# A four-layer graph network on one core: the second graph's gathered tiles folded and used one place later

**Profiler page.** How to read it: one execution, slowest core, us unless ns; L and a number is a source line. 1 busy time by engine, 2 the same in 40 slices (tenths; PEclk the granted TensorE clock), 3 DMA queues, 4 the chain that set the end, 5 groups by cost and what they waited for, 6 DMA issues and landing times. The chain is left out here.

```text
span 2547.9 us, 44023 instructions
## 1 busy us (share of the span) xinstructions
PE 2217.5 (87%) x13454; PEld 1089.3 (43%) x13454; DVE 2001.0 (79%) x6179; ACT 1253.9 (49%) x1587; POOL 1528.6 (60%) x1534
## 2 busy tenths in 40 slices
PE   5864488989999898979999898989999998989898
PEld 2432363335533563326533563336532563336422
DVE  7886378888888889878888889888888778745663
ACT  6423133674357633674457633673357523572255
POOL 4777776757675777757675776757675776000000
PEclk9986689999999999999999999999999999999999
DMA  6684368546784467545784468545873458110100
GB/s 149 106 109 77 66 76 106 75 113 76 104 94 114 82 76 108 86 103 72 105 94 115 81 75 108 83 105 75 110 97 89 57 51 112 11 58 1 34 18 9
DMA packets 119831, 208.85 MB, mean 82 GB/s; under 512 B 40594, under 2 KB 66324, under 8 KB 119588
## 3 DMA queue, kind: packets, MB, share of 16 engines
q0 software_dynamic: 48800, 100.04, 39.0%
q1 hardware_dynamic: 60804, 71.56, 9.3%
q10 hardware_dynamic: 9984, 34.35, 4.2%
HBM read 171.84 MB, written 8.39 MB: 71 GB/s over the span
## 5 line engine op out<-in xcount | busy, mean ns | idle before, releaser
L500 POOL DMA_INDIRECT rows<-hscr,idx x1525 | 1527.4, 1002 | 642.7 <-issue 509.6
L1347 ACT ACTIVATE U<-ps 128x1024 f32<-128x1024 f32 x512 | 522.0, 1024 | 347.3 <-PE ps L1915 335.5
L924 DVE CUSTOM_DVE_ANT_0 junk<-ps,mb 128x512 bf16<-128x512 f32 x768 | 510.7, 691 | 126.9 <-PE ps L1889 120.4
L1913 PE MATMUL ps<-U 99*128 99x512 bf16 x1024 | 390.5, 381 | 11.7 <-ACT U L1333 7.0
L1915 PE MATMUL ps<-mT,identbig 128*128 128x512 fp8e4 x1024 | 389.1, 380 | 0.0
L1889 PE MATMUL ps<-U 96*128 96x512 bf16 x768 | 292.7, 381 | 20.6 <-DVE mxp L924 9.0
L1926 PE MATMUL ps<-U,vaug 128*17 128x512 f32 x2048 | 270.3, 600 | 37.9 <-ACT U L1347 37.2
L1793 PEld LDWEIGHTS ps<-haug,U 128*128 128x128 f32 x2048 | 271.2, 206 | 3.6
L1793 PE MATMUL ps<-haug,U 128*128 128x131 f32 x2048 | 272.7, 292 | 0.0
L1716 PE MATMUL ps<-identb,onesb 128*128 128x512 bf16 (+1 forms) x1176 | 267.7, 367 | 0.0
L837 DVE SCALAR_TENSOR_TENSOR U<-U,dcs,ps 128x1024 f32<-128x1024 f32 x128 | 163.3, 1277 | 93.6 <-PE ps L1835 84.6
(11 more groups left out here) (226 smaller groups left out, 3011.8 us busy)
## 6 DMA issues: line engine op xcount, KB each, us to landing
adjk<-in_adj SPq DMA_DIRECT2D x64, 512.0 KB
adjm<-in_adj ACTq DMA_DIRECT2D x64, 512.0 KB
rows<-hscr,idx POOLq DMA_INDIRECT x1525
U<-parts SPq DMA_DIRECT2D x744, 32.0 KB
x<-in_x SPq DMA_DIRECT2D x8, 512.0 KB, 4.9
hscr<-hA SPq DMA_DIRECT2D x8, 512.0 KB
out_x<-U SPq DMA_DIRECT2D x8, 512.0 KB
U<-ones SPq DMA_DIRECT2D x64, 6.0 KB
```

Of the source, the lines that this page charges most:

```text
L500: pool.indirect_dma_start(out=rows[:, t % 2, k * C:(k + 1) * C], out_offset=None, in_=hscr[par][:, :], in_offset=bass.IndirectOffsetOnAxis ...
L924: V.tensor_tensor_reduce(out=junk[:, n * HALF:(n + 1) * HALF], in0=ps[:, MXB + n, :], in1=mb[:, t, n * HALF:(n + 1) * HALF], scale=1.0, sc ...
L1347: A.activation(PT3[:, n % 2, 2 * m:2 * m + 2, :], ps[:, 2 * m:2 * m + 2, :], ACT.Exp).then_inc(p_ready.sem, 1)
L1913: M(o, stackk[0:KS, h, k * P:(k + 1) * P], stackq[0:KS, h, ih * HALF:(ih + 1) * HALF], start=True, stop=False)
```

**Starting point.**

| | before |
|---|---|
| time, median of 3 runs | 2539.98 us (2539.09 to 2541.7) |
| profiled execution: time, span | 2549.75 us, 2547.9 us |
| TensorE matmul busy | 2217.5 us (87%) |
| VectorE busy | 2001.0 us (79%) |
| ScalarE busy | 1253.9 us (49%) |
| GpSimd busy | 1528.6 us (60%), all but 1.2 us of it 1525 gathers |
| VectorE's waits for gathered rows, 150 to 560 us | 41.9 us in 3 waits |

**Computes.**

```python
# layer 1 (A): the first S=25 neighbours of each node, elementwise maximum of their rows
scores = where(A != 0, -arange(N), -inf); vals, idx = top_k(scores, 25)
agg = X[idx].max over the 25 (a missing one is -inf; maximum with 0 where degree <= 25)
out = relu(concat([X, agg]) @ W0 + b0)
# layers 2 and 3: additive attention, masked by adj
h = x @ W; e = act(h @ a_src + (h @ a_dst).T); out = softmax(where(adj, e, -BIG)) @ h   (elu in layer 2)
# layer 4: 8 heads of dot-product attention over the same mask, D = 16
out = softmax(where(adj, q k^T / 4, -inf)) @ v @ Wo.T + bo
```

**Modification.** For graph 0's stage alone (`late` is 1 there and 0 elsewhere), each gathered tile t of graph 1 is folded, transposed, multiplied and added one place later than before: tile 1 where tile 2 stood, tile 2 inside the second attention layer, tile 3 where tile 4 stood, and so on; tile 7 stands after the last head maxima, and the fold of graph 2's tile 0 moves behind `normalise`. In `first`, graph 1's lists of tiles 4 and 5 are made after the fold of graph 0's tile 6, and those of tiles 6 and 7 after the last fold and the first norm; their last two rounds are made inside graph 0's first attention layer.

```diff
 # VectorE, stages
+                late = 1 if is_first(g) else 0
                     elif jt == 1:
-                        if is_first(g):
-                            beside(fold_rows, 1, 0)
                         ahead(stats_A, par)
                     elif jt == 2:
-                        if is_first(g):
-                            beside(fold_rows, 1, 1)
-                        else:
-                            beside(lists, 3, 1 - par, ROUNDS + 2, ROUNDS + 4)
+                        beside(lists, 3, 1 - par, ROUNDS + 2, ROUNDS + 4)
                     elif jt == 3:
                         beside(finish_rows, 0, 1 - par)
-                        if is_first(g):
-                            beside(fold_rows, 1, 2)
-                        else:
-                            beside(lists, 3, 1 - par, ROUNDS + 4)
+                        beside(lists, 3, 1 - par, ROUNDS + 4)
                         ahead(scales_A)
                     elif jt == 4:
-                        beside(fold_rows, 2, 0)
+                        beside(fold_rows, 2 - late, 0)
...
                 def beside_second(jt):
-                    if jt == 1:
+                    if jt == 1 and not late:
                         beside(finish_rows, 2, 1 - par)
+                    if late and jt in (3, 5, 7):
+                        beside(fold_rows, 2, (jt - 3) // 2)
...
-                beside(reduce_rows, 3)
+                if not late:
+                    beside(reduce_rows, 3)
                 beside(finish_rows, 1, 1 - par)
...
-                beside(reduce_rows, 4)
-                beside(finish_rows, 3, 1 - par)
+                beside(reduce_rows, 4 - late)
+                beside(finish_rows, 3 - late, 1 - par)
...
                 ahead(lists, 1, par, 4)
-                ahead(lists, 2, par)
-                ahead(reduce_rows, 0)
-                ahead(make_key, 7, ABANK)
-                beside(norm_rows_B, 0)
-                ahead(lists, 3, par, 0, ROUNDS + 2)
-                normalise(g)
+                if late:
+                    beside(reduce_rows, T - 1)
+                    ahead(lists, 2, par)
+                    ahead(make_key, 7, ABANK)
+                    beside(finish_rows, T - 1, 1 - par)
+                    beside(norm_rows_B, 0)
+                    ahead(lists, 3, par, 0, ROUNDS + 2)
+                    normalise(g)
+                    ahead(reduce_rows, 0)
+                else:
...
                 ahead(reduce_rows, 1)
 # VectorE, first
                 pair(n, 1, 1)
-                pair(n, 2, 1)
                 reduce_rows(a, 2 * PICKED)
                 finish_rows(a, 2 * PICKED, 0)
-                pair(n, 3, 1)
+                pair(n, 2, 1)
                 reduce_rows(a, T - 1)
                 finish_rows(a, T - 1, 0)
                 mark_empties(a, 0)
                 norm_rows_B(a, 0)
+                make_key(n, T - 2, MXB)
+                make_key(n, T - 1, MXB + 1)
+                lists(n, 3, 1, 0, ROUNDS + 2)
 # TensorE, last group of heads
+                    if slot == 28 and late:
+                        beside(agg_T, T - 1, n, T)
+                    if slot == 36 and late:
+                        beside(agg_out, T - 1)
```

More of the change, by code:

```diff
@@ L979, in beside_first @@
                     elif jt == 1:
-                        if is_first(g):
-                            beside(fold_rows, 1, 0)
                         ahead(stats_A, par)
                     elif jt == 2:
-                        if is_first(g):
-                            beside(fold_rows, 1, 1)
-                        else:
-                            beside(lists, 3, 1 - par, ROUNDS + 2, ROUNDS + 4)
+                        beside(lists, 3, 1 - par, ROUNDS + 2, ROUNDS + 4)
                     elif jt == 3:
                         beside(finish_rows, 0, 1 - par)
-                        if is_first(g):
-                            beside(fold_rows, 1, 2)
-                        else:
-                            beside(lists, 3, 1 - par, ROUNDS + 4)
+                        beside(lists, 3, 1 - par, ROUNDS + 4)
                         ahead(scales_A)
                     elif jt == 4:
-                        beside(fold_rows, 2, 0)
+                        beside(fold_rows, 2 - late, 0)
                     elif jt == 5:
-                        beside(fold_rows, 2, 1)
+                        beside(fold_rows, 2 - late, 1)
                     elif jt == 6:
@@ L1001, in beside_first @@
                     else:
-                        beside(fold_rows, 2, 2)
+                        beside(fold_rows, 2 - late, 2)
                 def beside_second(jt):
-                    if jt == 1:
+                    if jt == 1 and not late:
                         beside(finish_rows, 2, 1 - par)
+                    if late and jt in (3, 5, 7):
+                        beside(fold_rows, 2, (jt - 3) // 2)
                     if jt == 5:
@@ L1039, in stages @@
                 head_max(g, 0, lambda: None)
-                beside(finish_rows, 4, 1 - par)
-                beside(reduce_rows, 5)
-                head_max(g, 1, lambda: beside(finish_rows, 5, 1 - par))
+                beside(finish_rows, 4 - late, 1 - par)
+                beside(reduce_rows, 5 - late)
+                head_max(g, 1, lambda: beside(finish_rows, 5 - late, 1 - par))
                 ahead(lists, 1, par, 2, 4)
                 ahead(make_key, 4, ABANK)
-                beside(reduce_rows, 6)
-                head_max(g, 2, lambda: beside(finish_rows, 6, 1 - par))
+                beside(reduce_rows, 6 - late)
+                head_max(g, 2, lambda: beside(finish_rows, 6 - late, 1 - par))
                 ahead(make_key, 5, ABANK)
-                beside(reduce_rows, 7)
-                head_max(g, 3, lambda: beside(finish_rows, 7, 1 - par))
+                beside(reduce_rows, 7 - late)
+                head_max(g, 3, lambda: beside(finish_rows, 7 - late, 1 - par))
                 ahead(make_key, 6, ABANK)
                 ahead(lists, 1, par, 4)
-                ahead(lists, 2, par)
-                ahead(reduce_rows, 0)
-                ahead(make_key, 7, ABANK)
-                beside(norm_rows_B, 0)
-                ahead(lists, 3, par, 0, ROUNDS + 2)
-                normalise(g)
+                if late:
[8 more added lines that the diff above has]
+                else:
+                    ahead(lists, 2, par)
+                    ahead(reduce_rows, 0)
+                    ahead(make_key, 7, ABANK)
+                    beside(norm_rows_B, 0)
+                    ahead(lists, 3, par, 0, ROUNDS + 2)
+                    normalise(g)
                 ahead(reduce_rows, 1)
@@ L1409, in stages @@
                 add_rows_evac(g, 1)
-                beside(evac_agg, 2)
+                late = 1 if is_first(g) else 0
+                if not late:
+                    beside(evac_agg, 2)
                 add_exp(g, 1, bits_second)
-                beside(evac_agg, 3)
+                beside(evac_agg, 3 - late)
                 apply_high(g, 2)
@@ L1417, in stages @@
                 beside(load_mask, 1)
-                beside(evac_agg, 4)
+                beside(evac_agg, 4 - late)
                 beside(empties_row, MXB + 1)
@@ L1423, in bits_heads @@
                     if half == 3:
-                        beside(evac_agg, t + 1)
+                        beside(evac_agg, t + 1 - late)
                     if half == 6:
@@ L1445, in masks @@
                 def masks(half):
+                    if half == 12 and late:
+                        beside(evac_agg, T - 1)
                     if half == 0:
@@ L1982, in stages @@
                     mask_T(g, 2)
+                    pe.wait_ge(key_made.sem, key_made.of(a, T))
                     add_rows(g, 0)
@@ L2001, in listed @@
                             beside(agg_out, 0)
+                    elif jt == -1 and late:
+                        pe.wait_ge(abank_dve.sem, abank_dve.of(a, 2))
                     elif jt == -1:
@@ L2004, in listed @@
                     if jt == 4 - 2 * q:
-                        ahead(word_T_beside, 2 * q, a, 2 * q + 1)
+                        ahead(word_T_beside, 2 * q, a, 2 * q + 1 - (late and q))
                     if jt == 5 - q:
@@ L2008, in listed @@
                     if jt == 6:
-                        ahead(word_T_beside, 2 * q + 1, a, 2 * q + 1)
+                        ahead(word_T_beside, 2 * q + 1, a, 2 * q + 1 - (late and q))
                     if jt == T:
@@ L2015, in empties @@
                     erow_T(a, MXB + 1)
-                    agg_out(a, 4)
+                    agg_out(a, 4 - late)
                 add_attend(g, 0, lambda jt: listed(0, jt))
@@ L2026, in stages @@
                 add_colsum(g)
-                beside(agg_T, 2)
+                if not late:
+                    beside(agg_T, 2)
                 add_attend(g, 1, lambda jt: listed(1, jt))
-                beside(agg_T, 3, n, 4)
-                beside(agg_out, 3)
```

(18 more changed lines are left out.)

**Outcome.** About level: a run takes 0.4% less time than it did.

The change takes 2529.65 us (median of 6 runs, 2526.99 to 2531.62), the kernel before beside it 2538.99 us (2536.57 to 2541.7): 9.3 us less, ratio 0.996, 95% interval 0.9948 to 0.9972. Run again on another occasion beside the kernel before, it gave 0.9949 (0.9932 to 0.9965).

What follows compares the result with a forecast made beforehand. The prediction took GpSimd's chain of gathers, not TensorE or VectorE, as the limit where the change acts. A gain of 23 us less 1 to 4, about 21 us, gave 2519 us, range 2506 to 2534.

Steps and rivals of the forecast that it cites:

- the limit: Graph 0's stage: GpSimd's gathers, about 31 us a tile, land graph 1's tiles 1 to 3 at 265.6, 300.5, 334.7 us.
- the first half: Graph 0's stage: tile 1 holds VectorE until 265.6 us, after five logits tiles; first attention layer ends near 281, not 316.
- The start itself: Start of graph 0's stage: the fold at 213.62 us, the norm and graph 0's layers come about 12 us earlier.
- the buffer of graph 1's tile 2: Graph 0's second layer: freed near 344 us, GpSimd stands once; last gather lands near 541 us, leaving a 23 us gain.
- 23 less 1 to 4: Change from graph 0's stage to graph 1's: 23 us gain less 1 to 4 us given back, about 21 us.
- some 3 us at tile 3: After graph 0's normalise: tile 3 of graph 2 may be met some 3 us early.
- The other side: End of graph 0's heads: graph 1's last tile delays normalise, losing all 37 us and more; 2548 us; slower 0.07.
- the 37: Graph 0's heads: without the waits for tiles 2 and 3 of graph 1, they run about 37 us earlier.

Runs made afterwards that it cites:

- before again: The kernel before the change, unchanged, profiled a second time: its profiled execution took 2541.22 us.

**Why the prediction was right in its direction, and twice as large as the gain.**

**The main cause.** The kernel is faster because VectorE no longer stands in mid-layer for gathered rows in graph 0's stage: it waited 41.9 us for three tiles there before, and 10.2 us for one with the change. The change has two parts, and the folds are the one that pays. With the folds moved alone the kernel's ratio to before was 0.9929 (0.9905 to 0.9952); with the lists moved alone 1.0001 (0.9989 to 1.0013). New waits take part of it back: over the whole program VectorE still waits 27.4 us for rows, 6.9 of them for graph 0's last tile, ahead of the stage. The gain stays small because the end of the stretch is set by GpSimd's chain of gathers, which the change delays at one place: with the change GpSimd stood 7.39 us for the buffer of graph 2's tile 0, and VectorE then waited 4.81 and 5.54 us for graph 2's tiles 2 and 3. With that fold alone put ahead again the kernel took 0.9916 of the time before, instead of 0.996 and, repeated, 0.9949.

**Right: the limit and the first half.** The prediction said that graph 1's tile 1 lands at 265.6 us whatever VectorE does, and would hold it up after five logits tiles, and that the first attention layer would end near 281 us. Measured: the fold of tile 1 at 266.17 us after a wait of 10.19 us and five logits tiles, and VectorE's reciprocals behind the first layer from 281.3 us instead of 316.5. That an earlier start is only waited away follows from it, and the lists alone, at a ratio of 1.0001, show it. The start itself came 9.9 us earlier and not 12, as VectorE now met the rows of graph 0's last tile too early and waited 6.89 us.

**Wrong, but to the good: the buffer of graph 1's tile 2.** The prediction had that tile's fold end near 344 us, GpSimd stand for it, and graph 2's tile 1 land near 541 us, so that only 23 us of the lead could reach graph 1's stage. The fold ended at 332.35 us (332.06 and 0.29), GpSimd stood 3.61 us, and tile 1 of graph 2 was folded at 532.61 us without a wait. The lead at the first residual addition inside graph 1's stage was 32.4 us.

**The step that failed: what graph 1's stage gives back, "23 less 1 to 4".** The prediction allowed 1 to 4 us for what graph 1's stage gives back. It gave back 15.7 us: 10.35 us in the two waits for rows, and nearly all of the other 5.4 us in VectorE's longer waits for TensorE. TensorE ran slower there: between the folds of graph 2's tiles 2 and 3 its granted clock was 0.84 where it had been 1.00, with 11 us near its lower level of 1.2 GHz (0.53), and the same work took 33.1 us instead of 24.3. The prediction saw the fold of graph 2's tile 0 move behind `normalise` and counted two folds of VectorE's work there and some 3 us at tile 3. The fold's cost was another: it frees the buffer that the gather of graph 2's tile 2 needs. It ended at 532.7 us, and GpSimd had been free since 526 us. Before, GpSimd waited 16.55 us for this same fold, but with slack behind it. When that one fold was put back ahead of the wait for graph 1's last tile, where VectorE idled 9.57 us anyway, GpSimd's stop went, and the ratio to before was 0.9916 (0.99 to 0.9933) instead of 0.9949 (0.9932 to 0.9965) and 0.996 (0.9948 to 0.9972).

**Luck.** The two errors have opposite signs: 9 us too little lead into graph 1's stage, and some 12 to 15 us too little given back in it. Had only the first been put right, the forecast would have been near 2510 us and further from the result. So it is partly luck that 2519 us is no more than 10 us off and that the range of 2506 to 2534 us holds the result.

**What limits it then.** In that kernel GpSimd issued without a break from 330 to 657 us, and VectorE still waited 9.5 us for three tiles. With the lists put back too, the ratio was 0.9927 (0.9905 to 0.9949): no further gain that stands clear of the noise. The Trainium skill, in "DMA: Bandwidth & Descriptors", section "Issuing engine by pattern", names GpSimd as the engine for indirect DMAs. The traces here agree in that all 1525 gathers are GpSimd's, one at a time, most of them 0.94 us with 0.30 us between.

**The other side, foreseen and priced at nothing.** The prediction had the heads run 37 us earlier. VectorE began their second group 43.5 us earlier, and `normalise` only 35.4 us earlier, so that the 37 looks better met than it was. Between the two lies what the prediction named as the strongest way to a loss and left out of its sum: graph 1's last tile, used late, delays `normalise`. Its rows had been folded by 492.3 us, but its product stands late in TensorE's list, and VectorE stood 9.57 us for it until 513.74 us; TensorE then stood 7.35 us for `normalise` (0.7 us before). It cost a part of the lead and not all of it.

**What stays open.** By graph 1's residual addition, inside graph 2's stage, the trace leads by 16.6 us, and the medians by 9.3 and, repeated, 12.4 us. Behind that point two executions of the kernel before differ by 6.6 us by themselves, so the few us between could not be traced. Whether the moved lists cost anything inside the change is open too: without them the ratio was 0.9929, with an interval (0.9905 to 0.9952) that overlaps the change's.

**What to carry to other kernels.**

When a consumer is moved to wait less for a producer with two buffers, write down for each moved release when the producer would next want that buffer, and not only how long the consumer's work is. A place at which the producer idled 16 us before can become its tightest one after everything ahead of it has moved 35 us forward. And where the pace of the producer binds, starting the consumer earlier buys nothing: the lists alone moved a fold 9 us forward, and the wait behind it grew by nearly as much.

**What the runs showed of the hardware.**

A wait for rows costs more than its length. Between the folds of tiles 2 and 3 of graph 2, TensorE's granted clock was 1.00 in the kernel before, which didn't wait, and 0.84 in the change, where the stretch ended in a 5.54 us wait and followed one of 4.81 us. The clock fell to its lower level, 1.2 GHz, while TensorE stood 5.90 us behind the first of these waits, and for the 11 us from 574 us on it was 0.53. The other traces of this case order themselves the same way. By VectorE's wait for tile 2, the granted clock from the fold of tile 2 to that of tile 3 was:

| wait for graph 2's tile 2, us | granted clock | kernel |
|---|---|---|
| none | 1.00 | before, before again, lists alone |
| 1.02 | 0.95 | folds alone, with the fold of tile 0 ahead |
| 2.92 | 0.89 | the change, with the fold of tile 0 ahead |
| 3.68 | 0.89 | folds alone |
| 4.52 and 4.81 | 0.84 | the change, again and first |

These kernels differ in more than this one wait, so the order is what is shown, and not what a wait costs by itself.

The Trainium skill, in "TensorE: Matmul & The Clock Gate", section "HAM oscillation — how this bites in real kernels", tells of the same thing, waits for data that send TensorE back to its slower clock so that the next piece of work starts slow; the traces agree, at 0.84 to 0.95 with a wait against 1.00 without one.

Not every difference of the clock comes from the program: two kernels whose instructions are the same up to there took 9 us at a granted clock of 0.81 and 12 us at 0.60 for the same 57 matmuls of graph 0's second attention layer.
